# A graph layer pair on eight cores: five split buffers for four, a ring of 16 x1 tiles for 24, and two attention tiles per block as three float32r products

## The chip, the cores and the metric

The kernel runs on all 8 cores of one Trainium2 chip, each core on its own 1,250 of the 10,000 nodes, and the cores exchange nothing. The metric is the device time of the slowest core, in microseconds. Before the change it is 1356.42 us, the median of three runs (1356.1 to 1359.3).

## The reference, cut to what matters

```python
def _L0_gnn_ref(user_feat, item_feat, adj, W_item, b_item, W_user, b_user):
    h = item_feat @ W_item.T + b_item
    b = user_feat @ W_user.T + b_user
    return relu(adj @ h + b)                      # adj is 10000 x 10000, float32

def _L1_gnn_ref(h, adj, W, a):
    Wh = h @ W
    e = leaky_relu(Wh @ a[:128] + (Wh @ a[128:]).T, negative_slope=0.2)
    attention = softmax(where(adj > 0, e, NEG_INF), axis=1)
    return elu(attention @ Wh)

x = layernorm(x + _L0_gnn_ref(x, item_feat, adj, W_item, b_item, W_user, b_user))
x = layernorm(x + _L1_gnn_ref(x, adj, W, a))
```

`x` is 10000 x 128. The second layer needs the rows x1 of every node, so each core computes the first layer for all 10,000 nodes, and the second for its own 1,250 alone. Each core thus reads all 400 MB of `adj`.

## The kernel before, in words

**Blocks and chunks.** The 10,000 nodes are cut into 20 blocks of 512 (one of 272, which is block 2). A block's first layer is a contraction over 79 steps of 128 nodes. Four steps are a chunk: one DMA of 1,024 KB into one of 4 raw buffers (`raw`, `RAW = 4`, in `area_r`). A block has 20 chunks, c = 0 to 19, the last with three steps. Blocks 0 to 2 hold the core's own nodes and run interleaved, chunk by chunk. Blocks 3 to 19 follow one after the other.

**The split.** An fp32 product costs TensorE more than a float32r product, so a chunk is split in two halves, called parts here, of two steps each. ScalarE (ACT) writes the rounded value to `adj_hi` (`split_high`, L947). VectorE (DVE) writes the rest, raw minus hi, to `adj_lo` (`split_low`, L646). There are `SPLIT = 4` pairs of such buffers. TensorE (PE) then makes three float32r products for each step: hi by h_hi (L524), hi by h_lo (L525), and, when the rest is there, lo by h_hi (L529). ACT may write part p only when PE has contracted part p - SPLIT. SyncE loads chunk g only when DVE has split chunk g - 4.

**After a block.** While block k's chunks run, its predecessor is finished: relu on ACT at c = 2 (L968), residual on DVE at c = 3 (L706), four small products on PE at c = 4 (`z_rows`, L560), row statistics on DVE at c = 7, a deviation on ACT at c = 10, scores on DVE at c = 11, the rows x1 on ACT at c = 12 (L990), exponentials on ACT at c = 14, and a product on DVE at c = 15 (L772). `user_term` (L548) is two PE instructions at c = 15. The x1 tiles stand in `area_x`, a ring of `RING = 24` tiles of 128 rows, which also held the item features in the first stage (6 buffers of four tiles). ACT scales them by a column, two tiles at a time, at c = 17 and 18 (`right_factors`, L1017).

**The second layer.** From block 4 on one tile of x1 after another is contracted with the attention weights of the core's 1,250 rows. The table `SLOTS` says after which chunk: after c = 1, 5, 9, 13 and 17 while x1 tiles are there, which gives five tiles in each of blocks 4 to 10, and four (c = 1, 5, 9, 13) in blocks 11 to 18. DVE makes the weights at that chunk (`weigh`: L780 unpacks mask bits, L796 makes 128x1250 weights in one of two buffers `prob`), and PE contracts them behind the same chunk (`attend`, L576): three fp32 matmuls of 512, 512 and 226 columns, each of which is two instructions in the trace. Seven tiles are left for the end.

All of the order is written out by hand: each engine runs one list of chunks, and in it the other work stands at fixed c. Semaphores carry the data dependences.

## Time and profile before

| what | number |
|---|---|
| median of three runs | 1356.42 us |
| the profiled execution | 1357.38 us |
| its span on the slowest core (core 2) | 1355.7 us |
| spans of the eight cores | 1343.8 to 1355.7 us |
| PE busy | 1309.9 us (97%) |
| PE weight loads busy | 996.9 us (74%) |
| DVE busy | 1163.9 us (86%) |
| ACT busy | 995.9 us (73%) |
| DMA, mean over the span | 307 GB/s |

The profile shows one execution on its slowest core. The engine rows give busy time, not need: PE's matmuls overlap in it, so that 97% does not say that PE was the bound. The rate of PE is read from the starts of its instructions in the timeline.

### The profile page before, as it was taken

The page shows a single profiled execution, that of the slowest core. Times are in us where ns is not written, and L with a number is a line of the kernel's source. Part 1 is how long each engine was busy: PE and PEld are TensorE (multiplying, and loading weights), DVE is VectorE, ACT ScalarE, POOL GpSimd, SP SyncE. Part 2 cuts the span into 40 slices and gives each one's busy share as a digit, 9 for nine tenths or more (in the row PEclk, how much of TensorE's full clock was granted, in tenths as well). Part 3 has the DMA queues.
Part 4 walks back from the last instruction along what each step waited for, and adds up shares of the span by engine and source line. Part 5 has one row for each costly group of instructions (what it writes and reads, how often), then busy time and mean ns, then how long its engine had stood idle before and what let it go on. Part 6 is the DMA issues. An engine that isn't in the chain of part 4 may idle for free.

```text
span 1355.7 us, 16119 instructions; the slowest of 8 cores (1343.8 to 1355.7 us)
## 1 busy us (share of the span) xinstructions
PE 1309.9 (97%) x5509; PEld 996.9 (74%) x5509; DVE 1163.9 (86%) x1464; ACT 995.9 (73%) x1213; POOL 103.3 (8%) x136
## 2 busy tenths in 40 slices
PE   5999999999999999999999999999999999999995
PEld 4766757677777777777777777777777777777772
DVE  4898888898988898988888888898888889898986
ACT  5999996777676767676777777676767676767663
POOL 1111110301010101010000101010101010101011
PEclk9999999999999999999999999999999999999998
DMA  7999999999999999999999999999999999999950
GB/s 225 320 319 316 318 296 319 331 324 321 317 310 310 304 326 311 328 319 325 307 327 311 328 315 330 324 328 319 329 322 325 319 314 332 325 330 321 338 196 19
DMA packets 65745, 416.80 MB, mean 307 GB/s; under 512 B 7454, under 2 KB 9600, under 8 KB 19456
## 3 DMA queue, kind: packets, MB, share of 16 engines
q1 hardware_dynamic: 65664, 415.78, 95.2%
q8 instruction: 44, 0.72, 0.2%
q14 instruction: 37, 0.30, 0.1%
HBM read 415.11 MB, written 0.64 MB: 307 GB/s over the span
## 4 chain that ended last, share of the span: by engine, by line
PE 73%; DMA 11%; ACT 8%; DVE 5%; issue 3%; SPq 1%; POOL 0%; DVEq 0%; ACTq 0%
PE bank L524 19%; PE bank L529 19%; PE bank L525 19%; PE bank L576 12%; DMA area_r<-in_adj 10%; ACT adj_hi L947 4%; ACT mask_out L954 3%; DVE adj_lo L646 2%; DVE prob L796 1%; PE bank L560 1%; DMA area_x<-in_item_t 1%; PE bank L548 1%; PE bank L507 1%; ACT area_x L990 0%; ACT h_hi L936 0%
## 5 line engine op out<-in xcount | busy, mean ns | idle before, releaser
L646 DVE TENSOR_TENSOR adj_lo<-area_r,adj_hi 128x1024 fp32r<-128x1024 f32 (+3 forms) x780 | 907.0, 1195 | 153.2 <-ACT adj_hi L947 136.5
L947 ACT CAST adj_hi<-area_r 128x1024 fp32r<-128x1024 f32 (+3 forms) x800 | 771.5, 992 | 316.6 <-PE bank L529 199.1
L524 PE MATMUL bank<-adj_hi,h_hi 128*128 128x512 f32 (+1 forms) x1503 | 618.4, 412 | 3.7 <-ACT adj_hi L947 3.5
L525 PE MATMUL bank<-adj_hi,h_lo 128*128 128x512 f32 (+1 forms) x1503 | 580.4, 387 | 0.0
L529 PE MATMUL bank<-adj_lo,h_hi 128*128 128x512 f32 (+1 forms) x1503 | 468.8, 390 | 5.8 <-DVE adj_lo L646 5.3
L524 PEld LDWEIGHTS bank<-adj_hi,h_hi 128*128 128x128 f32 x1503 | 283.0, 188 | 77.1 <-issue 12.7
L529 PEld LDWEIGHTS bank<-adj_lo,h_hi 128*128 128x128 f32 x1503 | 278.5, 188 | 80.3 <-DVE adj_lo L646 25.5
L525 PEld LDWEIGHTS bank<-adj_hi,h_lo 128*128 128x128 f32 x1503 | 283.1, 188 | 63.6 <-issue 11.1
L576 PE MATMUL bank<-prob,area_x 128*128 128x512 f32 (+2 forms) x474 | 181.9, 521 | 7.9 <-DVE prob L796 4.6
L576 PEld LDWEIGHTS bank<-prob,area_x 128*128 128x128 f32 (+1 forms) x474 | 88.0, 191 | 98.9 <-issue 90.5
L480 POOL TENSOR_TENSOR x_acc<-x_acc,area_x 128x128 f32<-128x128 f32 (+1 forms) x79 | 73.7, 933 | 1067.1 <-ACT area_x L990 1032.8
L796 DVE SCALAR_TENSOR_TENSOR prob<-area_f,c_col,unpacked 128x1250 f32<-128x1250 f32 x79 | 119.8, 1517 | 3.8 <-PE bank L576 3.8
L954 ACT ACTIVATE mask_out<-area_r 128x2048 uint8<-128x2048 f32 (+3 forms) x60 | 94.4, 1574 | 0.0
L507 PE MATMUL bank<-area_r,prob 128*128 128x512 f32 (+1 forms) x114 | 51.7, 535 | 0.9 <-DMA area_r<-in_adj 0.9
L457 POOL TENSOR_TENSOR h_lo<-prob,h_hi 128x512 fp32r<-128x512 f32 (+1 forms) x20 | 26.2, 1310 | 159.3 <-ACT h_hi L936 159.3
L489 PE MATMUL bank<-area_f,area_x 128*128 128x128 f32 x158 | 24.5, 307 | 13.7 <-DMA area_x<-in_item_t 13.7
L489 PEld LDWEIGHTS bank<-area_f,area_x 128*128 128x128 f32 x158 | 22.6, 219 | 14.3 <-issue 10.8
L780 DVE TENSOR_SCALAR unpacked<-packed,bit_of 128x313 uint32<-128x313 uint32 x79 | 33.0, 419 | 0.1
L1017 ACT ACTIVATE area_x<-area_x,ab_col 128x127 f32<-128x127 f32 x79 | 27.2, 391 | 3.8 <-DVE ab_col L772 2.3
L628 DVE TENSOR_TENSOR prob<-bank,x_own 128x512 f32<-128x512 f32 (+1 forms) x20 | 13.5, 677 | 17.2 <-PE bank L489 17.2
L990 ACT ACTIVATE area_x<-bank,row_shift,rstd 128x128 f32<-128x128 f32 x75 | 28.1, 456 | 0.0
L657 DVE SCALAR_TENSOR_TENSOR halves<-mask_out 128x256 uint32<-128x256 uint32 (+1 forms) x60 | 22.3, 372 | 3.8 <-ACT mask_out L954 2.6
(89 smaller groups left out, 331.3 us busy)
## 6 DMA issues: line engine op xcount, KB each, us to landing
area_r<-in_adj SPq DMA_DIRECT2D x361, 1024.0 KB, 8.5
area_r<-in_adj SPq DMA_DIRECT2D x19, 768.0 KB, 7.7
area_r<-in_adj_narrow SPq DMA_DIRECT2D x19, 544.0 KB, 6.8
area_x<-in_item_t SPq DMA_DIRECT2D x19, 256.0 KB, 8.1
x_t<-in_x_t SPq DMA_DIRECT2D x19, 256.0 KB, 9.0
area_r<-in_adj_narrow SPq DMA_DIRECT2D x1, 408.0 KB, 5.2
out<-area_r SPq DMA_DIRECT2D x1, 320.0 KB
out<-area_r SPq DMA_DIRECT2D x1, 256.0 KB
```

The costliest lines, as they stand in the source:

```text
L480: nc.gpsimd.tensor_tensor(x1_acc[0:m, :], x1_acc[0:m, :], x1[0:m, x1_slot(t), :], ALU.add).then_inc(rows_summed, 1)
L489: mm = nc.tensor.matmul(h_banks[g % len(h_banks)][:, i * D:(i + 1) * D], item[:, g % ITEM_RING, i * P:(i + 1) * P], w_item_sb, start=True, ...
L507: nc.tensor.matmul(acc, h_sum[:, c % H_SUMS, s * D:(s + 1) * D], raw[:, g % RAW, s * w:(s + 1) * w], start=c == 0, stop=False).then_inc(wh ...
L524: nc.tensor.matmul(acc, h_hi[:, t, :], mine, start=t == 0 and not has_whole_step(g), stop=False)
L525: nc.tensor.matmul(acc, h_lo[:, t, :], mine, start=False, stop=False)
L529: mm = nc.tensor.matmul(acc, h_hi[:, t, :], adj_lo[:, b, i * w:(i + 1) * w], start=False, stop=False)
L576: mm = nc.tensor.matmul(acc2[n][:, 0:w], x1[0:m, x1_slot(b), :], prob[0:m, b % PROBS, lo:lo + w], start=b == 0, stop=b == STEPS - 1)
L646: nc.vector.tensor_tensor(low[rows, b, 0:n], raw[rows, g % RAW, lo:lo + n], adj_hi[rows, b, 0:n].bitcast(F32), ALU.subtract).then_inc(lo_m ...
L780: nc.vector.tensor_scalar(unpacked[:, b % PROBS, :], packed[:, step // BITS, 0:MASK_WORDS], bit_of[:, step % BITS:step % BITS + 1], None, ...
L796: nc.vector.scalar_tensor_tensor(out=prob[:, b % PROBS, 0:OWN_ROWS], in0=f_row[:, 0:OWN_ROWS], scalar=c_col[:, b:b + 1], in1=unpacked[:, b ...
L947: nc.scalar.copy(adj_hi[:, b, 0:n], raw[:, g % RAW, lo:lo + n]).then_inc(hi_made, 1)
L954: nc.scalar.activation(mask_out[:, g % 2, 0:n * w].rearrange("p (s i) -> p s i", i=w), raw[:, g % RAW, 0:n * width_of(k)].rearrange("p (s ...
```

## The change

There are three edits. `SPLIT` goes from 4 to 5. `RING` goes from 24 to 16, and the item buffers with it from 6 to 4; this and the sharing of `mask_out` and `halves` with `prob_lo` make room for the new tiles. And two tiles per block, those of the slots c = 1 and c = 13 in blocks 4 to 18 (30 tiles in all, `SPLIT_TILES`), are contracted as three float32r products: ACT rounds the x1 tile and the weights one chunk later (`weights_high`), DVE makes the two rests two chunks later (`weights_low`), and PE contracts three chunks later (`attend_split`), that is after c = 4 and c = 16.

```diff
-SPLIT = 4
+SPLIT = 5
-RING = 24
+RING = 16
...
+SPLIT_TILES = [b for g, b in SLOTS.items() if chunk(g)[0] < NB - 1 and chunk(g)[1] in (1, 13)]
+HI_AFTER, LO_AFTER, ATTEND_AFTER = 1, 2, 3
...
+            def attend_split(b):
+                n_split, m = SPLIT_TILES.index(b), rows_of(b)
+                pe.wait_ge(right_lo_made, n_split + 1)
+                pe.wait_ge(weights_hi_made, n_split + 1)
+                for n, (lo, w) in enumerate(L2_COLS):
+                    nc.tensor.matmul(acc2[n][:, 0:w], right_hi[0:m, :], prob_hi[0:m, lo:lo + w], start=b == 0, stop=False)
+                for n, (lo, w) in enumerate(L2_COLS):
+                    nc.tensor.matmul(acc2[n][:, 0:w], right_lo[0:m, :], prob_hi[0:m, lo:lo + w], start=False, stop=False)
+                pe.wait_ge(weights_lo_made, n_split + 1)
+                for n, (lo, w) in enumerate(L2_COLS):
+                    mm = nc.tensor.matmul(acc2[n][:, 0:w], right_hi[0:m, :], prob_lo[0:m, lo:lo + w], start=False, stop=False)
+                mm.then_inc(step_contracted, 1)
...
-                if g in SLOTS:
+                if g in SLOTS and SLOTS[g] not in SPLIT_TILES:
                     attend(SLOTS[g])
+                if SLOTS.get(g - ATTEND_AFTER) in SPLIT_TILES:
+                    attend_split(SLOTS[g - ATTEND_AFTER])
...
+            def weights_low(b):
+                n_split = SPLIT_TILES.index(b)
+                dve.wait_ge(right_hi_made, n_split + 1)
+                if n_split > 0:
+                    dve.wait_ge(step_contracted, SPLIT_TILES[n_split - 1] + 1)
+                nc.vector.tensor_tensor(right_lo[:, :], x1[:, x1_slot(b), :], right_hi[:, :].bitcast(F32), ALU.subtract).then_inc(right_lo_made, 1)
+                dve.wait_ge(weights_hi_made, n_split + 1)
+                nc.vector.tensor_tensor(prob_lo[:, 0:OWN_ROWS], prob[:, b % PROBS, 0:OWN_ROWS], prob_hi[:, :].bitcast(F32), ALU.subtract).then_inc(weights_lo_made, 1)
...
+            def weights_high(b):
+                n_split = SPLIT_TILES.index(b)
+                act.wait_ge(right_made, next(n for n, pair in enumerate(PAIRS) if b in pair) + 1)
+                if n_split > 0:
+                    act.wait_ge(step_contracted, SPLIT_TILES[n_split - 1] + 1)
+                nc.scalar.copy(right_hi[:, :], x1[:, x1_slot(b), :]).then_inc(right_hi_made, 1)
+                act.wait_ge(weights_made, b + 1)
+                nc.scalar.copy(prob_hi[:, :], prob[:, b % PROBS, 0:OWN_ROWS]).then_inc(weights_hi_made, 1)
```

PE's queue before, in block 4 from the end of chunk 1, where tile 0 is contracted (L524, L525 and L529 are a part, L576 the tile):

```order
776 L524 MATMUL bank<-adj_hi,h_hi 128x512
777 L525 MATMUL bank<-adj_hi,h_lo 128x512
778 L529 MATMUL bank<-adj_lo,h_hi 128x512 x2
779 L576 MATMUL bank<-prob,area_x 128x512 x2
780 L576 MATMUL bank<-prob,area_x 128x226
781 L524 MATMUL bank<-adj_hi,h_hi 128x512
```

The tile stands directly behind the chunk at which its weights are made. The same tile in PE's queue of the changed kernel, at the end of chunk 4 of that block (L540 is the old L529, L571 the old L560):

```order
808 L540 MATMUL bank<-adj_lo,h_hi 128x512 x2
809 L571 MATMUL bank<-z_right,y 128x130 x4
810 L599 MATMUL bank<-prob_hi,right_hi 128x512 x2
811 L599 MATMUL bank<-prob_hi,right_hi 128x226
812 L601 MATMUL bank<-prob_hi,right_lo 128x512 x2
813 L601 MATMUL bank<-prob_hi,right_lo 128x226
814 L604 MATMUL bank<-prob_lo,right_hi 128x512 x2
815 L604 MATMUL bank<-prob_lo,right_hi 128x226
816 L535 MATMUL bank<-adj_hi,h_hi 128x512
```

The tile moved behind three more chunks and behind `z_rows`, and it is nine matmuls in place of three. DVE's queue before, from chunk 0 of a block with five tiles to its chunk 5 (a row x4 is two chunks, L780 with L796 is `weigh`, L706 the residual):

```order
462 L646 TENSOR_TENSOR adj_lo<-area_r,adj_hi 128x1024 [waits part_contracted,hi_made] x4
463 L780 TENSOR_SCALAR unpacked<-packed,bit_of 128x313 [waits weights_made]
464 L796 SCALAR_TENSOR_TENSOR prob<-area_f,c_col,unpacked 128x1250 [waits step_contracted,mask_unpacked,columns_made]
465 L646 TENSOR_TENSOR adj_lo<-area_r,adj_hi 128x1024 [waits part_contracted,hi_made] x4
466 L706 TENSOR_TENSOR y<-y,x_t 128x512 [waits relu_done]
467 L646 TENSOR_TENSOR adj_lo<-area_r,adj_hi 128x1024 [waits part_contracted,hi_made] x4
```

And the same stretch of the changed kernel (L672 is the old L646):

```order
478 L672 TENSOR_TENSOR adj_lo<-area_r,adj_hi 128x1024 [waits part_contracted,hi_made] x4
479 L806 TENSOR_SCALAR unpacked<-packed,bit_of 128x313 [waits weights_made]
480 L822 SCALAR_TENSOR_TENSOR prob<-area_f,c_col,unpacked 128x1250 [waits step_contracted,mask_unpacked,columns_made]
481 L672 TENSOR_TENSOR adj_lo<-area_r,adj_hi 128x1024 [waits part_contracted,hi_made] x4
482 L732 TENSOR_TENSOR y<-y,x_t 128x512 [waits relu_done]
483 L831 TENSOR_TENSOR right_lo<-area_x,right_hi 128x128 [waits step_contracted,right_hi_made]
484 L833 TENSOR_TENSOR prob_lo<-prob,prob_hi 128x1250 [waits weights_hi_made]
485 L672 TENSOR_TENSOR adj_lo<-area_r,adj_hi 128x1024 [waits part_contracted,hi_made] x4
```

Two subtractions now stand between the parts of chunk 3 and those of chunk 4. ACT's queue of the changed kernel has two more copies behind the parts of chunk 2 and the relu (L984 is the old L947):

```order
395 L984 CAST adj_hi<-area_r 128x1024 [waits part_contracted,adj_loaded2]
396 L984 CAST adj_hi<-area_r 128x1024 [waits part_contracted]
397 L1005 ACTIVATE y<-bank,b_user_col 128x512 [waits z_rows_ready,part_contracted]
398 L1062 CAST right_hi<-area_x 128x128 [waits step_contracted,right_made]
399 L1064 CAST prob_hi<-prob 128x1250 [waits weights_made]
400 L984 CAST adj_hi<-area_r 128x1024 [waits part_contracted,adj_loaded3]
```

Before, the relu was followed directly by the casts of chunk 3; the copy of the weights now waits there for DVE's `weigh`.

## Rows read from the trace of the kernel before

**Rows 1.** Busy time by stretch, cores 2 and 6: us, then by engine, clock, DMA share, GB/s.

```profile
330.00:790.00 460.00, 459.95 (x1911) 354.95 (x1910) 402.92 (x446) 327.20 (x389) 25.23 (x28) 1.00 0.99 317
790.00:1306.00 516.00, 511.46 (x2149) 397.07 (x2148) 449.06 (x495) 373.20 (x447) 28.85 (x32) 1.00 0.99 325
...
790.00:1306.00 516.00, 515.93 (x2174) 402.51 (x2174) 457.94 (x504) 377.18 (x450) 28.81 (x32) 1.00 0.97 323
```

**Rows 2.** Timeline of PE, core 2, user term: start us, us, engine, line, operation.

```profile
590.70 1.02 PE L548 MATMUL bank<-x_t,w_user_sb 128*128 128x512 f32 x2
...
656.63 1.02 PE L548 MATMUL bank<-x_t,w_user_sb 128*128 128x512 f32 x2
...
788.52 1.02 PE L548 MATMUL bank<-x_t,w_user_sb 128*128 128x512 f32 x2
...
1306.18 1.02 PE L548 MATMUL bank<-x_t,w_user_sb 128*128 128x512 f32 x2
```

**Rows 3.** The same on core 6.

```profile
717.78 1.02 PE L548 MATMUL bank<-x_t,w_user_sb 128*128 128x512 f32 x2
...
783.71 1.02 PE L548 MATMUL bank<-x_t,w_user_sb 128*128 128x512 f32 x2
...
1294.32 1.02 PE L548 MATMUL bank<-x_t,w_user_sb 128*128 128x512 f32 x2
```

**Rows 4.** Timeline of PE, core 2, around chunk 1's tile in block 9.

```profile
607.12 0.62 PE L529 MATMUL bank<-adj_lo,h_hi 128*128 128x512 f32 x2
...
608.25 0.39 PE L525 MATMUL bank<-adj_hi,h_lo 128*128 128x512 f32 x1
608.48 0.62 PE L529 MATMUL bank<-adj_lo,h_hi 128*128 128x512 f32 x2
...
611.96 0.39 PE L529 MATMUL bank<-adj_lo,h_hi 128*128 128x512 f32 x1
```

**Rows 5.** Timeline of PE in the block of 272 columns.

```profile
101.27 0.29 PE L525 MATMUL bank<-adj_hi,h_lo 128*128 128x272 f32 x1
101.40 0.29 PE L524 MATMUL bank<-adj_hi,h_hi 128*128 128x272 f32 x1
```

**Rows 6.** Waits, core 2, 330 to 790 us: us in total, times, longest.

```profile
ACT adj_hi L947 <- PE bank L529: 120.9, 164, 3.6
ACT adj_hi L947 <- DMA area_r<-in_adj: 10.8, 18, 1.4
```

**Rows 7.** Waits, core 2, 790 to 1306 us.

```profile
ACT adj_hi L947 <- DMA area_r<-in_adj: 79.7, 77, 2.1
ACT adj_hi L947 <- PE bank L529: 61.4, 106, 2.5
PE bank L576 <- DVE prob L796: 4.0, 8, 0.8
```

**Rows 8.** Timeline of DVE, core 2, chunks 1 and 2 of block 9.

```profile
604.58 2.36 DVE L646 TENSOR_TENSOR adj_lo<-area_r,adj_hi 128x1024 fp32r<-128x1024 f32 x2 [0.19 <-ACT adj_hi L947]
606.86 0.38 DVE L780 TENSOR_SCALAR unpacked<-packed,bit_of 128x313 uint32<-128x313 uint32 x1
607.15 1.52 DVE L796 SCALAR_TENSOR_TENSOR prob<-area_f,c_col,unpacked 128x1250 f32<-128x1250 f32 x1
608.58 2.36 DVE L646 TENSOR_TENSOR adj_lo<-area_r,adj_hi 128x1024 fp32r<-128x1024 f32 x2
```

**Rows 9.** Groups of instructions, whole span, core 2: busy us, mean ns, idle before.

```profile
L947 ACT CAST adj_hi<-area_r 128x1024 fp32r<-128x1024 f32 x703 | 721.1, 1050 | 314.3 <-PE bank L529 197.4 <-DMA area_r<-in_adj 115.2
L646 DVE TENSOR_TENSOR adj_lo<-area_r,adj_hi 128x1024 fp32r<-128x1024 f32 x703 | 843.7, 1229 | 149.9 <-ACT adj_hi L947 135.2 <-PE bank L529 4.2
L1017 ACT ACTIVATE area_x<-area_x,ab_col 128x127 f32<-128x127 f32 x79 | 27.2, 391 | 3.8 <-DVE ab_col L772 2.3 <-POOL x_acc L480 1.5
L706 DVE TENSOR_TENSOR y<-y,x_t 128x512 f32<-128x512 f32 x19 | 13.0, 684 | 1.8 <-ACT y L968 1.8
```

**Rows 10.** DMA issues: KB each, median us from issue to landing.

```profile
area_r<-in_adj SPq DMA_DIRECT2D x361, 1024.0 KB, 8.5
```

More of the change, by code:

```diff
@@ L211, in two_graph_layers @@
         prob = sb("prob", [P, PROBS, OWN_PAD])
+        prob_hi = sb("prob_hi", [P, OWN_ROWS], F32R)
+        right_hi = sb("right_hi", [P, D], F32R)
+        right_lo = sb("right_lo", [P, D], F32R)
         h_sum = prob[:, :, :].rearrange("p b w -> p (b w)")[:, 0:H_SUMS * CH * D].rearrange("p (b w) -> p b w", b=H_SUMS)
@@ L216, in two_graph_layers @@
         w_item_sb, w_att_sb, w_att_t_sb, drop_last = (area_f[:, i * D:(i + 1) * D] for i in range(4))
-        mask_out = sb("mask_out", [P, 2, CH * IB], U8)
-        halves = sb("halves", [P, 2, IB // 4], U32)
+        with ExitStack() as only_while_packing:
+            mask_out = only_while_packing.enter_context(nc.sbuf_tensor("mask_out", [P, 2, CH * IB], U8))
+            halves = only_while_packing.enter_context(nc.sbuf_tensor("halves", [P, 2, IB // 4], U32))
+        prob_lo = sb("prob_lo", [P, OWN_PAD], F32R)
         nibble = sb("nibble", [P, IB // 4], U32)
@@ L314, in two_graph_layers @@
         weights_made = sem("weights_made")
+        right_hi_made = sem("right_hi_made")
+        right_lo_made = sem("right_lo_made")
+        weights_hi_made = sem("weights_hi_made")
+        weights_lo_made = sem("weights_lo_made")
         step_contracted = sem("step_contracted")
@@ L853, in _ @@
                     weigh(SLOTS[g])
+                if SLOTS.get(g - LO_AFTER) in SPLIT_TILES:
+                    weights_low(SLOTS[g - LO_AFTER])
                 if g >= CHUNKS - 2:
@@ L1055, in _ @@
                     right_factors(RIGHT_SLOTS[g])
+                if SLOTS.get(g - HI_AFTER) in SPLIT_TILES:
+                    weights_high(SLOTS[g - HI_AFTER])
             k = NB - 1
```

## The prediction

> **What bounds the kernel now.** I read the busy time by stretch first, then how long one block takes on two cores, then the waits, and last the timeline of one chunk.
>
> From 330 to 790 us PE is busy 459.95 of 460 us, at a granted clock of 1.00 (the full 2.4 GHz) [rows 1]. Busy time alone would not prove a bound, so look at one block. The user term stands at the same place in every block. On core 2 two of them start at 590.70 and 656.63, 65.93 us apart [rows 2]; on core 6 they start at 717.78 and 783.71, again 65.93 us apart [rows 3]. The slowest core and the fastest have the same period, to the hundredth. In it PE starts one float32r matmul of 512 columns right behind another, six in 1.36 us (607.12 to 608.48), 0.227 us each [rows 4]. So in blocks with five attention tiles PE is the bound, and what it saves comes off the time.
>
> From block 11 on there are four tiles per block. Core 6 goes from 783.71 to 1294.32 in 8 blocks, 63.83 us each [rows 3]. That is one tile less: 65.93 - 63.83 = 2.10. The timeline agrees: from part to part over the tile it is 611.96 - 608.48 = 3.48 us, less 1.36 is 2.12 [rows 4]. Core 2 takes (1306.18 - 788.52) / 8 = 64.71 us for the same blocks [rows 2], 0.88 more. There ACT waits 79.7 us for DMAs, 77 times, where it waited 10.8 us before, and PE waits for the weights, 8 times, once per block [rows 6, 7]. So the late blocks of the slow core are bound by transfers part of the time, at 325 GB/s [rows 1]. But ACT also waits 61.4 us for PE in the same stretch [rows 7]: the need within a block is uneven, and the transfers do not bind all of the time. A transfer takes 8.5 us from issue to landing where a chunk lasts some 3.2 us (64.71 over 20 chunks) [rows 2, 10], so two or three are always under way.
>
> The Trainium skill (Perfetto Trace Analysis, Identifying the Most-Contended Engine) says that matmul busy time says little, and to judge TensorE's headroom by how busy the weight loads are. They are busy 354.95 of 460 us, 77% [rows 1], so by that rule PE would have headroom here; what would follow is the second rival below. The equal periods and the unbroken starts speak against it.
>
> **PE's saving.** A float32r matmul of 512 columns takes 0.227 us from start to start [rows 4], one of 272 columns 0.13 (101.27 to 101.40) [rows 5]. For 226 columns I take 0.11; the bounds are 0.10 (0.227 scaled by columns) and 0.13. Nine matmuls are 3 x (0.227 + 0.227 + 0.11) = 1.69 us, with bounds 1.66 and 1.75. The tile cost 2.10, so each saves 0.41 us (0.35 to 0.44). Two tiles are 0.82 us per block, 30 tiles 12.3 us. Blocks with five tiles would need 65.11, those with four 63.01.
>
> The Trainium skill (TensorE: Matmul & The Clock Gate, Back-to-back issue gap) gives columns / 2.4 + 2.5 ns for a lone warm matmul, 216 ns for 512 and 97 ns for 226 columns; as an estimate by it a tile is 1.59 us and 30 tiles save 15.3. The row has 227 ns for 512, so the row decides.
>
> **What DVE and ACT pay.** DVE gets two subtractions per tile. For 128x1250 the nearest row is L646, 1.229 us for 1024 columns [rows 9]; two back to back take 2.36 [rows 8], so the second adds 1.13 to 1.14. Scaled by columns it is 1.39, at most the 1.52 of L796, which has 1250 columns [rows 8]. For 128x128 the bounds are nothing and the 0.68 of L706, four times as wide [rows 9]; I take 0.2. That is 1.6 us per tile (1.4 to 2.2), 3.2 per block. DVE is busy 402.92 of 460 us, 88% [rows 1]; it goes to 93%.
>
> ACT gets a copy of 128x1250, 1.28 us by the cast's 1.05 for 1024 [rows 9] (at most 1.52), and one of 128x128, near the 0.39 of L1017 [rows 9]: 3.3 us per block. It is busy 71% and waits 120.9 us for PE in those 460 [rows 1, 6], so the work itself is hidden. Its copy waits for `weigh`, with the casts of chunks 3 and 15 queued behind it. DVE has chunk 2 (or 14) to split in the meantime, which takes 2.3 us, longer than the 1.3 of the copy; so DVE does not run dry.
>
> **The lead.** What matters is how far DVE is ahead of PE when the work piles up. In block 9 DVE finishes the second part of chunk 1 at 604.58 + 2.36 = 606.94 [rows 8], and PE uses it at 608.48 [rows 4]: 1.54 us ahead. The limit is the number of buffers: ACT waits for PE. The fifth pair lets ACT start one part sooner, 1.36 us, so the lead becomes about 2.8. Then, up to the first part of chunk 4:
> - `weigh`: the next part ends at 608.58 + 1.22 = 609.80 [rows 8], 2.86 after the last, 1.14 of it its own. It takes 1.72.
> - The attention tile no longer stands there to give DVE 2.1 us. Five parts give back 1.36 - 1.14 = 0.22 each, 1.1.
> - The residual takes 0.65 and the two subtractions 1.6.
>
> 2.8 - 1.72 + 1.1 - 0.65 - 1.6 = -0.07. The lead is used up just when PE reaches `z_rows` and the tile, which refill it. I count 0.15 us of waiting per block, 0 to 0.5 by the bounds. At chunks 13 to 16 there is no residual, and the user term's 0.9 us helps: no wait.
>
> With 0.82 - 0.15 = 0.67, the seven blocks with five tiles (14 split tiles) give 4.7 us.
>
> **The late blocks.** These can give nothing, if 325 GB/s is all that core 2 gets, or 8 x (64.71 - 63.01) = 13.6 us, if the transfers keep up. One more buffer pair bridges 1.36 us of unevenness, and the wait of PE for the weights of chunk 1 goes, since that tile is contracted three chunks later. Against it, all cores ask for more at once, and the stretches without a tile grow to 8 chunks (17 to 4) and 7 (10 to 16). I take 0.3 us per block, near the lower end: 2.4 us.
>
> **The ring and the first stage.** Rows of block k are written at c = 12 of block k + 1 and now wait for 4k - 13 contracted tiles; by then 5k - 12 (blocks with five) or 4k - 2 are done. There is no wait. Item loads run three groups ahead of their use, so four buffers are enough. If either did wait, a transfer's 8.5 us [rows 10] would be the price, once. The fifth pair might give the first stage something; I count nothing.
>
> **The sum.** 4.7 + 2.4 = 7.1 us. The profiled execution took 1357.38 us (span 1355.7 and 1.7 around it); it would take 1350.3. The median of the runs stands 1.0 lower, at 1356.42: 1349.3, so 1349.
>
> **Rivals.**
> 1. *Nothing binds but PE.* The fifth pair takes the late waits too. 30 x 0.41 = 12.3, and 8 x 0.88 = 7.0, less about 1 for the lead: 1338 us. For it: core 6 shows that 63.83 can be held for 8 blocks. Against it: 63.01 asks for 325 x 64.71 / 63.01 = 334 GB/s on core 2, more than these rows show on either core. Chance 0.13.
> 2. *Transfers bind.* With all eight cores faster, DMA-late chunks appear in the early blocks as well, and the late ones stay at 64.7. The saving on PE turns into waits of ACT for DMAs: from 1354.5, where only 2 us are left, to 1356.4. For it: DMA share 0.99 in both stretches [rows 1], and 8.5 us to land [rows 10]. Against it: the early blocks need only 317 x 65.93 / 65.11 = 321 GB/s, and core 2 had 325 later. Chance 0.25; of this 0.05 is the rule on weight loads, with PE no bound at all.
> 3. *DVE becomes late (slower).* If the lead at chunk 1 stays at about 1.5, because ACT is held up by its copies and its wait for `weigh`, then PE waits 1.54 - 1.72 + 1.1 - 0.65 - 1.6, about 1.4 us, at chunk 4 of each block. 15 blocks x 1.4 is 21, less 12.3 is 9 slower: 1365. With the same at chunk 16 it is 1386. It decides from 0.82 us of waiting per block. For it: DVE at 93%, and the attention tile that gave it time is gone from chunks 1 and 13. Against it: ACT's spare time. Chance 0.15.
>
> **How the numbers follow.** The forecast has 0.47, with its own range of 1344 to 1353. The measurement cannot tell less than 0.3%, 4.1 us, from no change. Faster by more than that (under 1352.3): nine tenths of the forecast and all of rival 1, with a little of rival 2, 0.58. Within it: the rest of the forecast and most of rival 2, 0.27. Slower: 0.15. The range leaves out the lower half of rival 1 and the upper half of rival 3: 1339 to 1362.
>
> **What would show it.** Right: user terms of the early blocks 65.1 to 65.4 us apart on all cores; nine matmuls of a tile in 1.7 us; hardly any wait of L540 for L672. Wrong: waits of L540 for DVE at chunks 3 and 4 over 0.8 us per block (rival 3), early periods that differ from core to core with ACT waiting for DMAs (rival 2), or late periods of 63.0 (rival 1). A split tile of 1.9 us or more would take away the saving itself.

## The result and the profile after

The changed kernel takes 1362.99 us in the median (1361.36 to 1364.23, 4 runs), the kernel before 1356.87 beside it. The ratio is 1.0042, with a 95% interval of 1.0028 to 1.0055: slower by 0.4%, where 1349 was forecast and 1362 was the upper end of the range. The profiled execution took 1362.74 us.

The page of the changed kernel, its slowest core, busy us:

```profile
span 1361.0 us, 16475 instructions; the slowest of 8 cores (1342.0 to 1361.0 us)
PE 1304.4 (96%) x5599; PEld 1004.5 (74%) x5599; DVE 1200.1 (88%) x1524; ACT 1025.1 (75%) x1273; POOL 102.5 (8%) x136
```

PE is busy 5.5 us less, DVE 36.2 more and ACT 29.2 more, and the end is 5.3 us later. Where the time went shows in the busy time by stretch and in the user terms of that core, which is core 3:

```profile
330.00:790.00 460.00, 457.55 (x1969) 361.54 (x1968) 424.55 (x478) 344.15 (x421) 25.27 (x28) 1.00 0.99 320
790.00:1306.00 516.00, 504.02 (x2168) 396.18 (x2166) 460.49 (x519) 381.95 (x469) 28.87 (x32) 1.00 0.98 322
```

```profile
326.31 1.02 PE L559 MATMUL bank<-x_t,w_user_sb 128*128 128x512 f32 x2
...
721.01 1.02 PE L559 MATMUL bank<-x_t,w_user_sb 128*128 128x512 f32 x2
786.58 1.02 PE L559 MATMUL bank<-x_t,w_user_sb 128*128 128x512 f32 x2
...
1245.81 1.02 PE L559 MATMUL bank<-x_t,w_user_sb 128*128 128x512 f32 x2
1311.52 1.02 PE L559 MATMUL bank<-x_t,w_user_sb 128*128 128x512 f32 x2
```

Two more user terms of the kernel before, core 2, blocks 4 and 18:

```profile
324.94 1.02 PE L548 MATMUL bank<-x_t,w_user_sb 128*128 128x512 f32 x2
...
1241.60 1.02 PE L548 MATMUL bank<-x_t,w_user_sb 128*128 128x512 f32 x2
```

From block 4's user term to block 11's are seven blocks: 788.52 - 324.94 = 463.58 us before, 786.58 - 326.31 = 460.27 after, 3.3 us less. At 786.58 the slowest core stands 1.9 us ahead of the one before [rows 2]. But the tile of chunk 13, which used to be contracted ahead of the user term of chunk 15, now comes behind it, at chunk 16. So in blocks 4 to 18 the changed kernel still owes one tile at this mark, and in work done it is hardly ahead at block 11. Eight blocks later it stands at 1311.52, 5.3 behind: (1311.52 - 786.58) / 8 = 65.62 us per block, against 64.71. The eighth of these blocks holds the owed tile too; the first seven take (1245.81 - 786.58) / 7 = 65.60, against (1241.60 - 788.52) / 7 = 64.73. PE, busy 511.46 of 516 us there before [rows 1], is busy 504.02, and the rate fell from 325 to 322 GB/s. So the blocks with five tiles got faster, and the late blocks took back more than that. The waits of this core in the late blocks, where [rows 7] has those of before:

```profile
ACT adj_hi L984 <- DMA area_r<-in_adj: 101.2, 93, 2.6
...
ACT adj_hi L984 <- PE bank L540: 32.2, 54, 2.4
PEld bank L540 <- DVE adj_lo L672: 19.5, 22, 1.9
...
PE bank L540 <- DVE adj_lo L672: 10.4, 8, 1.4
```

ACT's wait for DMAs went from 79.7 to 101.2 us, its wait for PE from 61.4 to 32.2, and PE now waits for DVE's rests, a row of PE that did not exist: 8 times, once per block. PE's weight loads wait for them 19.5 us, where it was 0.7. One of these times, in block 15, on DVE, ACT and PE (start us, us, engine, line, operation, idle before):

```profile
998.18 2.36 DVE L672 TENSOR_TENSOR adj_lo<-area_r,adj_hi 128x1024 fp32r<-128x1024 f32 x2 [0.92 <-ACT adj_hi L984]
1000.45 0.38 DVE L806 TENSOR_SCALAR unpacked<-packed,bit_of 128x313 uint32<-128x313 uint32 x1
1000.75 1.51 DVE L822 SCALAR_TENSOR_TENSOR prob<-area_f,c_col,unpacked 128x1250 f32<-128x1250 f32 x1
1002.18 2.35 DVE L672 TENSOR_TENSOR adj_lo<-area_r,adj_hi 128x1024 fp32r<-128x1024 f32 x2
1005.50 2.36 DVE L672 TENSOR_TENSOR adj_lo<-area_r,adj_hi 128x1024 fp32r<-128x1024 f32 x2 [0.96 <-ACT adj_hi L984]
1007.77 0.69 DVE L732 TENSOR_TENSOR y<-y,x_t 128x512 f32<-128x512 f32 x1
1008.38 0.29 DVE L831 TENSOR_TENSOR right_lo<-area_x,right_hi 128x128 fp32r<-128x128 f32 x1
1008.58 1.46 DVE L833 TENSOR_TENSOR prob_lo<-prob,prob_hi 128x1250 fp32r<-128x1250 f32 x1
1009.95 4.63 DVE L672 TENSOR_TENSOR adj_lo<-area_r,adj_hi 128x1024 fp32r<-128x1024 f32 x4
```

```profile
997.09 2.00 ACT L984 CAST adj_hi<-area_r 128x1024 fp32r<-128x1024 f32 x2 [1.28 <-DMA area_r<-in_adj]
1000.61 2.00 ACT L984 CAST adj_hi<-area_r 128x1024 fp32r<-128x1024 f32 x2 [1.52 <-DMA area_r<-in_adj]
...
1003.28 1.24 ACT L1064 CAST prob_hi<-prob 128x1250 fp32r<-128x1250 f32 x1
1004.42 1.99 ACT L984 CAST adj_hi<-area_r 128x1024 fp32r<-128x1024 f32 x2
1007.04 2.00 ACT L984 CAST adj_hi<-area_r 128x1024 fp32r<-128x1024 f32 x2 [0.63 <-DMA area_r<-in_adj]
1010.20 2.00 ACT L984 CAST adj_hi<-area_r 128x1024 fp32r<-128x1024 f32 x2 [1.17 <-DMA area_r<-in_adj]
```

```profile
1001.89 0.61 PE L540 MATMUL bank<-adj_lo,h_hi 128*128 128x512 f32 x2
...
1008.27 0.62 PE L540 MATMUL bank<-adj_lo,h_hi 128*128 128x512 f32 x2
...
1009.41 0.39 PE L536 MATMUL bank<-adj_hi,h_lo 128*128 128x512 f32 x1
1011.22 0.73 PE L540 MATMUL bank<-adj_lo,h_hi 128*128 128x512 f32 x2 [1.42 <-DVE adj_lo L672]
```

DVE ends the second part of chunk 1 at 998.18 + 2.36 = 1000.54, and PE uses it at 1001.89: a lead of 1.35 us. ACT's casts of chunks 1 and 2 (997.09 and 1000.61) both waited for their DMA, so DVE could not be further ahead. DVE then makes the weights, splits chunks 2 and 3, adds the residual, and makes the two rests. The first part of chunk 4 comes from 1009.95 on, and PE stands still for 1.42 us until it is there. It lost time before that, too: from 1001.89 to 1008.27 are four parts, 6.38 us in place of 4 x 1.36 = 5.44. In the mean over all cores and the blocks 11 to 18, the lead at this part of chunk 1 is 1.7 us and the gap at chunk 4 is 1.1; in blocks 5 to 10 they are 2.7 and 0.2.

### The profile page after: what moved, and what is told of

Same layout as the page of the kernel before. It is cut to its first block, busy times and chain, and to the rows that moved or that the text cites. A ratio compares the mean times of both kernels' runs of the same rounds, so it can differ in the third digit from the quotient of the medians.

```text
span 1361.0 us, 16475 instructions; the slowest of 8 cores (1342.0 to 1361.0 us)
## 1 busy us (share of the span) xinstructions
PE 1304.4 (96%) x5599; PEld 1004.5 (74%) x5599; DVE 1200.1 (88%) x1524; ACT 1025.1 (75%) x1273; POOL 102.5 (8%) x136
## 4 chain that ended last, share of the span: by engine, by line
PE 53%; DMA 16%; DVE 11%; ACT 10%; issue 9%; SPq 1%; POOL 0%; DVEq 0%; ACTq 0%
DMA area_r<-in_adj 15%; PE bank L540 15%; PE bank L535 14%; PE bank L536 14%; DVE adj_lo L672 8%; PE bank L587 6%; ACT adj_hi L984 5%; ACT mask_out L991 2%; PE bank L571 1%; ACT prob_hi L1064 1%; DMA area_x<-in_item_t 1%; PE bank L599 1%; PE bank L601 1%; PE bank L604 1%; DVE prob_lo L833 1%
## 5 line engine op out<-in xcount | busy, mean ns | idle before, releaser
L672 DVE TENSOR_TENSOR adj_lo<-area_r,adj_hi 128x1024 fp32r<-128x1024 f32 (+3 forms) x780 | 898.2, 1194 | 120.6 <-ACT adj_hi L984 114.3
L984 ACT CAST adj_hi<-area_r 128x1024 fp32r<-128x1024 f32 (+3 forms) x800 | 761.2, 992 | 290.1 <-DMA area_r<-in_adj 202.9
L540 PE MATMUL bank<-adj_lo,h_hi 128*128 128x512 f32 (+1 forms) x1503 | 472.4, 392 | 20.6 <-DVE adj_lo L672 19.4
L540 PEld LDWEIGHTS bank<-adj_lo,h_hi 128*128 128x128 f32 x1503 | 275.3, 188 | 105.9 <-DVE adj_lo L672 53.5
L587 PE MATMUL bank<-prob,area_x 128*128 128x512 f32 (+1 forms) x294 | 112.2, 519 | 3.1 <-ACT area_x L1055 3.0
L587 PEld LDWEIGHTS bank<-prob,area_x 128*128 128x128 f32 x294 | 55.8, 191 | 55.3 <-issue 48.6
L833 DVE TENSOR_TENSOR prob_lo<-prob,prob_hi 128x1250 fp32r<-128x1250 f32 x30 | 43.7, 1456 | 0.0
L1064 ACT CAST prob_hi<-prob 128x1250 fp32r<-128x1250 f32 x30 | 37.2, 1241 | 0.0
```

The source lines that it names most:

```text
L540: mm = nc.tensor.matmul(acc, h_hi[:, t, :], adj_lo[:, b, i * w:(i + 1) * w], start=False, stop=False)
L587: mm = nc.tensor.matmul(acc2[n][:, 0:w], x1[0:m, x1_slot(b), :], prob[0:m, b % PROBS, lo:lo + w], start=b == 0, stop=b == STEPS - 1)
L672: nc.vector.tensor_tensor(low[rows, b, 0:n], raw[rows, g % RAW, lo:lo + n], adj_hi[rows, b, 0:n].bitcast(F32), ALU.subtract).then_inc(lo_m ...
L833: nc.vector.tensor_tensor(prob_lo[:, 0:OWN_ROWS], prob[:, b % PROBS, 0:OWN_ROWS], prob_hi[:, :].bitcast(F32), ALU.subtract).then_inc(weigh ...
L984: nc.scalar.copy(adj_hi[:, b, 0:n], raw[:, g % RAW, lo:lo + n]).then_inc(hi_made, 1)
L1064: nc.scalar.copy(prob_hi[:, :], prob[:, b % PROBS, 0:OWN_ROWS]).then_inc(weights_hi_made, 1)
```

## The closed loop of raw buffers

A chunk can be loaded only when the split of the chunk four before it has ended. From the landing times of the chunks and the ends of L672 one can therefore work out two durations: from issue to landing, and from landing to the end of the chunk's split, the *hold*. With n raw buffers a chunk takes their sum over n. I took the means over all cores and the 160 chunks of blocks 11 to 18, with the mean block of the eight cores beside it (between the ends of the splits); the last column is the hold less what a landed chunk waits for its first cast, that is the time from the first cast to the end of the split. It holds the work of ACT and DVE, and what they wait for between the two parts.

| kernel | raw buffers | issue to landing | hold | sum / n | block / 20 | hold less wait |
|---|---|---|---|---|---|---|
| before | 4 | 8.41 | 4.46 | 3.22 | 3.21 | 3.85 |
| changed | 4 | 8.20 | 4.77 | 3.24 | 3.24 | 4.37 |

That the sum over n is the block proves nothing by itself: it comes out so wherever a load is issued as soon as its buffer is free, also where PE is the bound and landed chunks wait 2.8 us (3.18 and 3.19 with five raw buffers, five pairs and fp32 tiles, below). What the table shows is which term grew. Landing got no slower, 0.2 us faster even. The hold got 0.3 longer, and the wait in it shorter: from first cast to end of split it is 0.5 us more per chunk. Half of that also stands in the run with five pairs and no split tiles (4.10), so only the other half goes with the added work. That this work holds the raw buffers and so delays the loads is theory A of the experiments. Theory B is that the tiles' new places cost, eight chunks without a tile and then two close together. Theory C is that the transfers had no more to give.

## Experiments

The runs were made on five chips. The kernel before takes 1349 to 1351 us on four of them and 1357 on the fifth; so ratios to the kernel before on the same chip are compared, and the differences that decide were run again side by side on one chip at the end. All runs have 16 x1 tiles in the ring. Each diff is cut, and is against the changed kernel. The early blocks are the mean period of the user terms from block 4 to 11, the late ones that from block 11 to 18; the kernel before has 66.11 and 64.28 in the mean of its cores, the changed kernel 65.62 and 65.06.

**The ring alone.**

```diff
-SPLIT = 5
+SPLIT = 4
...
+SPLIT_TILES = []
```

> The ring of 16 alone: four pairs, all tiles fp32 at their old places. Every theory: no difference, ratio 0.998 to 1.002, so that the gain of the run with five pairs (0.9953) is the fifth pair's. If the smaller ring costs or gives something, that shows here.

Measured: 1.0004 (0.9994 to 1.0013). The ring costs nothing.

**Five pairs alone.**

```diff
+SPLIT_TILES = []
```

> Five pairs of split buffers and the ring of 16, all attention tiles as fp32 at their old places. Theory A (the four raw buffers are a closed loop; what DVE and ACT add between the landing of a chunk and the end of its split slows the loads): nothing is added there and ACT gets to the chunks a little sooner, so early blocks stay at PE's 65.93 us and the late ones of the slow cores go from 64.7 towards 63.8: 1350 to 1356 us. Theory B (the place of the tiles is what costs): the same, since nothing moves. Theory C (the transfers have no more to give in the late blocks): 1356, late blocks unchanged. A time above 1360 would put the loss on the fifth pair or the smaller ring itself.

Measured: 0.9953 (0.9941 to 0.9965), 1344.27 us. The late blocks take 63.6 us on every core (63.7 on one), less than the fastest core of the kernel before, and the early ones 65.74 (two cores average 65.98). Its waits and stretch on its slowest core, 790 to 1306 us:

```profile
ACT adj_hi L984 <- DMA area_r<-in_adj: 87.8, 92, 2.4
...
ACT adj_hi L984 <- PE bank L540: 46.3, 81, 1.9
```

```profile
790.00:1306.00 516.00, 515.82 (x2181) 404.65 (x2180) 454.52 (x504) 373.67 (x449) 28.95 (x32) 1.00 0.96 324
```

ACT waits for DMAs as much as before, and yet PE is busy 515.82 of 516: the fifth pair carries PE over these waits. So theory C is wrong as it stands: the same transfers serve a block in 63.6 us. And the fifth pair alone is a gain of 0.5%, which the split tiles more than undo.

**The tiles with four pairs.**

```diff
-SPLIT = 5
+SPLIT = 4
```

> Four pairs, ring of 16, with the 30 tiles as three float32r products, three chunks later. Theory A: the work lengthens the hold of the raw buffers as in the changed kernel, and with one part less of lead PE waits more at chunks 2 to 4: 1366 to 1375 us. Theory B: also slower than the changed kernel, by about the part of lead that is missing, 1.4 us in 15 blocks at most. If the fifth pair was no help at all it stays at 1363.

Measured: 1.0196 (1.0182 to 1.0209), 1376.98 us, worse than expected. The early blocks take 67.30 us on every core. Its waits, 330 to 790 us:

```profile
ACT adj_hi L984 <- PE bank L540: 96.4, 111, 2.9
...
PE bank L540 <- DVE adj_lo L672: 7.6, 8, 1.1
```

The period is the same on all cores, so this is not transfers. It is the slower rival of the prediction as it was put there: with the lead of four pairs DVE is too late at chunk 4 and again at 14 to 16. In the mean of the early blocks the rest is ready 1.3 to 1.5 us before PE needs it at chunk 1, and at chunks 4, 14 and 16 PE starts on it 0.1 us after it is ready. 67.30 - 65.11 is 2.2 us of waiting per block; the rival's price was 1.4 for one place and 2.8 for both.

**The work alone, and the move alone, with four pairs.** Both also have `SPLIT = 4`. In the first, ACT and DVE make copies and rests that PE does not read; in the second there are no copies and rests, and PE contracts the tiles as fp32 three chunks later.

```diff
-                if g in SLOTS and SLOTS[g] not in SPLIT_TILES:
+                if g in SLOTS:
                     attend(SLOTS[g])
-                if SLOTS.get(g - ATTEND_AFTER) in SPLIT_TILES:
-                    attend_split(SLOTS[g - ATTEND_AFTER])
```

```diff
-                    attend_split(SLOTS[g - ATTEND_AFTER])
+                    attend(SLOTS[g - ATTEND_AFTER])
...
-                    weights_high(SLOTS[g - HI_AFTER])
...
-                    weights_low(SLOTS[g - LO_AFTER])
```

> Four pairs, ring of 16. ACT and DVE make the rounded copies and the rests for the 30 tiles as in the changed kernel, but PE contracts every tile as fp32 at its old place and never reads them. This is the price of the copies and subtractions alone. Theory A: the hold from landing to the end of the split grows by some 0.3 to 0.5 us per chunk in the late blocks, whose period goes from 64.2 to 64.9 or more on the average core; the early ones stay near 65.9 or rise a little: 1361 to 1370 us. Theory B and C: the work lies in idle time of both engines, 1356 to 1358 us.

> Four pairs, ring of 16, no copies and no subtractions: the 30 tiles stay fp32 and are only contracted three chunks later, behind chunks 4 and 16. Theory A: PE's need is unchanged and the hold is not longer, so 1355 to 1359 us. Theory B: the eight chunks without a tile starve PE, and the tiles behind chunks 4 and 5 stand together: late periods of 65 and more, 1362 to 1370 us.

Measured: the work 1.0047 (1.0034 to 1.0060), the move 1.0056 (1.0044 to 1.0068). The late blocks take 64.5 us in both, the early ones 66.1 with the work and 66.35 with the move. With four pairs both cost about the same, neither is hidden, and theories A and B each have a part. The sum of the two is 1%, though, while together they cost 2% in spite of PE's saving: work and move fall on the same lead.

**The same two with five pairs.**

> The changed kernel with five pairs, but PE contracts the 30 tiles as fp32 at their old places and never reads the copies and rests that ACT and DVE make. Against the kernel with five pairs alone (0.9953 of before) this adds the work alone. Theory A (the work holds the raw buffers longer, so the loads start later): the hold from the start of the casts to the end of the split grows as in the changed kernel, late periods rise from 63.6 to 64.3 or more, 0.3% to 0.6% over the five pairs alone: ratio 0.998 to 1.001. Theory B (the places of the tiles cost, the work is hidden): ratio 0.995 to 0.996.

> Five pairs; the 30 tiles stay fp32 and are contracted three chunks later, with no copies and no rests. Against the five pairs alone this adds the move alone. Theory A: ratio 0.995 to 0.997, early periods 65.9. Theory B (eight chunks without a tile, then two tiles one chunk apart): late periods 64.3 or more, ratio 0.999 to 1.003.

Measured: the work 1.0005 (0.9996 to 1.0015), the move 0.9961 (0.9948 to 0.9974). Against 0.9953 for five pairs alone the move costs 0.1%, within the uncertainty, and the work 0.5%. These two ran on one chip, 1350.36 and 1344.40 us. With the fifth pair the places of the tiles no longer matter by themselves; the copies and rests do. With the work the late block is 64.0 us on average and up to 64.4 on single cores, for 63.6, while the early ones stay (65.77 for 65.80): where PE sets the pace the work is hidden, and where the loads do it is not. The hold less wait went from 4.1 to 4.4 us, as theory A has it. But these prices do not add up to the changed kernel: 0.5% and 0.1%, less 30 x 0.35 = 10.5 us that PE saves, would be a gain of some 2 us. The rest is what work and move cost only together; the table of leads below shows where.

**Half the load.** The changed kernel with transfers that can't be late. It leaves out half of the data of each chunk from block 4 on, so its output is wrong; it is there for its time alone.

```diff
+                if k > FIRST:
+                    n, src = n // 2, src[:, 0:n // 2]
                 sp.dma_start(raw[:, g % RAW, 0:n], src).then_inc(adj_loaded[g % RAW], 16)
```

> The changed kernel, but from block 4 on each chunk's DMA moves only the first half of its columns (the rest of the raw buffer keeps older data), so the transfers can never be late. What is left is what PE, ACT and DVE do to each other. If late transfers are what takes the gain (theories A and C), ACT's waits for DMAs vanish and the periods go to 65.1 to 65.4 early and 63.0 to 63.4 late on all cores: ratio 0.985 to 0.990. If it is DVE's lead at chunks 2 to 4 by itself, they stay where they are, 65.3 to 65.9 and 64.5 to 65.3: ratio 0.998 to 1.005.

Measured: 0.9915 (0.9902 to 0.9928), 1338.49 us. The periods are as the first case has them, on all cores: 65.35 early and 63.2 late. The ratio is a little above that case's 0.985 to 0.990. Late transfers thus take 1.5 to 1.9 us per late block in the changed kernel (64.7 to 65.1, by the chip), and the rest is between PE, ACT and DVE.

**Five raw buffers, four pairs, with the tiles.**

```diff
-RAW = 4
+RAW = 5
...
-SPLIT = 5
+SPLIT = 4
```

> Five raw buffers, four pairs, the 30 tiles as three float32r products. With four raw buffers and four pairs the early blocks took 67.5 us on every core, ACT waiting for PE and not for transfers; that is the lead of DVE, which a raw buffer doesn't widen. So early blocks stay at 67.4 to 67.6, late ones go from 65.9 to 65.4 to 65.9, ratio 1.014 to 1.020. If late loads were the cause there too, early blocks fall to 66.5 or less and the ratio to 1.010 or less.

Measured: 1.0093 (1.0080 to 1.0106). The early blocks stay at the 67.30 of four raw buffers, as expected; the late ones go to 65.13 on every core, lower than expected, and so is the ratio, which the other case had at 1.010 or less, though with early blocks of 66.5. There are thus two limits, one behind the other: the raw buffers for the loads, and the pairs for DVE's lead.

**Five raw buffers and five pairs, without split tiles.** There is room for both without the tiles' copies, with two packing buffers moved into `area_f`.

```diff
-RAW = 4
+RAW = 5
...
+SPLIT_TILES = []
...
+        halves = area_f[:, 4 * D:4 * D + IB // 2].bitcast(U32).rearrange("p (h w) -> p h w", h=2)
+        nibble = area_f[:, 4 * D + IB // 2:4 * D + IB // 2 + IB // 4].bitcast(U32)
```

> Five raw buffers and five pairs, all tiles fp32 at their old places (packing buffers moved to make room). Theory A (loads are held back by the four raw buffers): where loads bind, in blocks 0 to 3 and here and there after, a fifth raw buffer lets them start sooner; the late blocks are at PE's need already (63.6), so the gain over five pairs alone is 2 to 6 us: ratio 0.991 to 0.994. Theory C (the transfers give no more): ratio 0.995 as with five pairs alone.

Measured: 0.9913 (0.9900 to 0.9926), 1338.09 us. This version beats both kernels. Its waits from 790 to 1306 us:

```profile
ACT adj_hi L979 <- PE bank L535: 128.9, 185, 2.4
...
ACT adj_hi L979 <- DMA area_r<-in_adj: 2.9, 5, 0.9
```

ACT waits for DMAs 2.9 us where it waited 87.8 with four raw buffers and five pairs. The late blocks gain nothing from that (63.55), as they were at PE's need; the gain is in blocks 0 to 3, where block 3 takes 116.3 us from user term to user term in place of 118.1, and the first user term comes at 131.1 in place of 133.8 (means of the cores, on two chips). Side by side on one chip, below, the user term of block 4 comes 4.3 us sooner and the end 3.8.

**One split tile per block.**

```diff
+SPLIT_TILES = [b for g, b in SLOTS.items() if chunk(g)[0] < NB - 1 and chunk(g)[1] == 13]
```

> The changed kernel with one split tile per block (the one of chunk 13) in place of two. PE saves 0.35 us per block, half. Theory A: half of the work is held against the raw buffers, and chunk 1 keeps its tile, so late blocks lie at 63.3 to 64.0: ratio 0.994 to 0.998. If the loss is all in the tile of chunk 1 (the lead used up at chunk 4), ratio 0.991 to 0.994, better than five pairs alone. If each tile costs the same, ratio 0.999 to 1.001.

Measured: 0.9979 (0.9966 to 0.9992), between five pairs alone and the changed kernel. The ratio is in the first case's band; late blocks 63.4 to 64.4. The loss is not the tile of chunk 1 alone.

**The rests on GpSimd.**

```diff
-                nc.vector.tensor_tensor(prob_lo[:, 0:OWN_ROWS], prob[:, b % PROBS, 0:OWN_ROWS], prob_hi[:, :].bitcast(F32), ALU.subtract).then_inc(weights_lo_made, 1)
+                nc.gpsimd.tensor_tensor(prob_lo[:, 0:OWN_ROWS], prob[:, b % PROBS, 0:OWN_ROWS], prob_hi[:, :].bitcast(F32), ALU.subtract).then_inc(weights_lo_made, 1)
```

> The changed kernel with the two subtractions per tile on GpSimd, which is busy 8%, in place of DVE. Theory A: DVE's part of the added hold goes, so late periods fall towards 63.5 and early ones to 65.1 to 65.3: ratio 0.990 to 0.998. If the two engines' accesses get in each other's way, L672 gets longer than its 1.22 us while GpSimd runs, and the gain is smaller or none: ratio 0.998 to 1.01. Theory B: no change from 1.004.

Measured: 1.0357 (1.0339 to 1.0376), far worse than any theory had it. Two groups of this run (busy us, mean ns), and then one time when both engines work at once, on its slowest core (start us, us):

```profile
L687 DVE TENSOR_TENSOR adj_lo<-area_r,adj_hi 128x1024 fp32r<-128x1024 f32 x703 | 908.0, 1330 | 124.9 <-ACT adj_hi L988 120.0 <-PE bank L555 1.1
L492 POOL TENSOR_TENSOR prob_lo<-prob,prob_hi 128x1250 fp32r<-128x1250 f32 x30 | 98.4, 3281 | 5.2 <-ACT prob_hi L1068 5.0
```

```profile
341.07 7.61 DVE L687 TENSOR_TENSOR adj_lo<-area_r,adj_hi 128x1024 fp32r<-128x1024 f32 x4
...
342.69 3.78 POOL L492 TENSOR_TENSOR prob_lo<-prob,prob_hi 128x1250 fp32r<-128x1250 f32 x1
```

The subtraction takes 3.28 us on GpSimd for 1.46 on DVE, and DVE's own split goes from 1.229 us [rows 9] to 1.330 on the mean of 703. Nearly all of it is in the splits that meet GpSimd's subtractions: four of them take 7.61 us here, where four took 4.63 in the rows of block 15. From 330 us on, 76 of this core's splits overlap one of these subtractions and take 2.12 us on the mean, up to 3.93; the 475 that overlap nothing on GpSimd take 1.215. 703 x 0.1 us is 71 us more on DVE, more than the 52 it was relieved of (43.7 us for 30 rests of the weights, 8.6 for those of the x1 tiles). The Trainium skill (Perfetto Trace Analysis, Optimizing Scalar/DVE Operations) says that the two share an SBUF read port and that moving work between them might not help; these numbers agree, and here it hurt.

**Five and five with the tiles.** All of the changed kernel with a fifth raw buffer; the tiles' copies need the room, so the low part of the first layer's right factor is shortened. The products of the steps above 51 thus read a wrong low part: the run gives a time, and is not a kernel to use as it is.

```diff
-RAW = 4
+RAW = 5
...
-        h_lo = sb("h_lo", [P, STEPS - 1, D], F32R)
+        LOW = 52
+        h_lo = sb("h_lo", [P, LOW + CH, D], F32R)
...
+                        nc.tensor.matmul(acc, h_lo[:, t if t < LOW else t - 26, :], mine, start=False, stop=False)
```

> The changed kernel with a fifth raw buffer. To make room, the low part of the first layer's right factor keeps tiles 0 to 51 alone, and the products of the later steps read tiles 26 lower, in the same number of matmuls of the same shape. Theory A (in the changed kernel the copies and rests hold the four raw buffers longer and delay the loads): with five, the transfers are early and the periods are those of the run with half the load, 65.35 early and 63.2 late on all cores: ratio 0.985 to 0.991, below the 0.9913 of five and five without split tiles or equal to it. Theory C' (faster PE asks for more than the transfers give, 63.2 a block being too much): late periods stay at 64.0 or more, ACT waiting for DMAs, ratio 0.993 to 1.000.

> The changed kernel unaltered, on the chip of the other runs, as the base to compare them with. All theories: ratio 1.0028 to 1.0055 as in its first measurement, if the chip doesn't matter.

Measured: 0.9870 (0.9853 to 0.9888), with the late blocks at 63.3 to 64.0; and the changed kernel again at 1.0042 (1.0027 to 1.0057), as the first time. Both ran on the one chip of these where the kernel before takes 1357 us.

**Four side by side.** On one chip, the kernel before at 1349.15 us:

> Five pairs and the ring of 16 alone, again, beside the changed kernel on one chip. Theory A: 0.7% to 1.1% below the changed kernel. If the tiles cost less on this chip, nearer.

> Five raw buffers and five pairs without split tiles, again. 63.55 us in the late blocks on every core, 0.3% to 0.5% below the run with five pairs alone, more if the transfers of this chip are later.

> Five raw buffers and five pairs with the split tiles (low part of the first layer's right factor shortened as before). Theory A: at or below five and five without split tiles, by up to 30 x 0.35 less 15 x 0.3, some 6 us (0.4%). Theory C' (a block in 63.2 us is more than the transfers give): late blocks 63.4 to 64.0 on the slow cores, level with five and five without split tiles within 0.3%.

> The changed kernel, beside the three others on one chip: 1.003 to 1.007 of before.

| kernel | us | ratio | 95% interval | late block, mean of cores |
|---|---|---|---|---|
| four raw, five pairs, fp32 tiles | 1343.52 | 0.9958 | 0.9944 to 0.9971 | 63.6 |
| four raw, five pairs, split tiles (the changed kernel) | 1352.42 | 1.0024 | 1.0015 to 1.0033 | 64.7 |
| five raw, five pairs, fp32 tiles | 1337.47 | 0.9909 | 0.9895 to 0.9923 | 63.55 |
| five raw, five pairs, split tiles | 1332.47 | 0.9876 | 0.9861 to 0.9891 | 63.2 |

The same split tiles cost 8.9 us with four raw buffers and gain 5.0 with five, on one chip; so it is the raw buffers that decide whether they gain. The changed kernel's 1.0024 lies a little under the 1.003 to 1.007 that was expected, and five pairs alone 0.66% below it, where 0.7% was the least expected. The last kernel's waits from 790 to 1306 us on its slowest core, and three of its user terms:

```profile
ACT adj_hi L988 <- PE bank L544: 66.2, 98, 2.4
ACT adj_hi L988 <- DMA area_r<-in_adj: 45.2, 54, 2.1
```

```profile
1089.41 1.02 PE L563 MATMUL bank<-x_t,w_user_sb 128*128 128x512 f32 x2
...
1152.60 1.02 PE L563 MATMUL bank<-x_t,w_user_sb 128*128 128x512 f32 x2
...
1216.16 1.02 PE L563 MATMUL bank<-x_t,w_user_sb 128*128 128x512 f32 x2
```

The first two user terms are 63.19 us apart; the last two are 63.56 apart, one of the few blocks of this core that are not 63.2. In this kernel issue to landing is 9.17 us and the hold 6.65, of which 1.75 are waiting: (9.17 + 6.65) / 5 is 3.16, the block over 20. On the chip where the kernel before takes 1357 us the same kernel had blocks of up to 64.0 with 10.4 us from issue to landing, so there 63.2 us per block may be near what the transfers can give. No run tests that; that much of theory C stays open.

Where the tiles' price arises shows in DVE's lead over PE in the late blocks: from the end of a part's split to the start of PE's first matmul on it, in us, means over the eight cores and blocks 11 to 18. PE starts on a rest that it waited for 0.1 us after it is ready, so 0.1 is no lead at all. The work alone and the move alone are the runs above, on a chip where the kernel before takes 1349 us as here.

| kernel (five pairs) | second part of chunk 1 | first part of chunk 4 | gap of PE there |
|---|---|---|---|
| four raw, fp32 tiles | 2.4 | 3.2 | 0 |
| four raw, the work alone | 1.9 | 1.0 | 0.07 |
| four raw, the move alone | 2.3 | 0.9 | 0 |
| four raw, split tiles (the changed kernel) | 2.0 | 0.1 | 1.0 |
| five raw, split tiles | 2.7 | 0.1 | 0.02 |

Work and move each take 2.2 to 2.3 us of the lead of 3.2 at chunk 4. One alone fits in it, both do not, and PE stands still. The fifth raw buffer lets DVE start from 2.7 at chunk 1, and then the lead lasts just until PE reaches chunk 4.

## Why the prediction was wrong

**What bounds the kernel: right for the early blocks, half right for the late ones.** With five tiles a block went from 66.11 to 65.62 in the mean of the cores. That is 0.49 of the 0.67 forecast, and 0.31 of it comes with five pairs alone (65.80): so PE's need was below the 65.93 that was read as its need, and the four pairs held it back a little. An equal period on all cores rules out the transfers, but not the pairs; the 67.30 on every core with four pairs and split tiles is a clearer case. That the late blocks of a slow core were bound by transfers "part of the time" was right, but it was taken as a matter of the transfers' rate. It is a matter of when they are allowed to start. The runs had late loads out of the way, and then the block was the same on every core, 63.55 with fp32 tiles. The Trainium skill (Perfetto Trace Analysis, Identifying the Most-Contended Engine) says to judge TensorE's headroom by MFU (the share of the peak arithmetic rate) and by the busy share of the weight loads; by the weight loads alone, busy 77%, PE would have been free, and these runs disagree.

**PE's saving: right, a little too large.** Three matmuls of a product take 0.57 us, and the tile 1.73, where 1.69 was worked out. Rows of core 6 in the changed kernel:

```profile
717.97 0.73 PE L599 MATMUL bank<-prob_hi,right_hi 128*128 128x512 f32 x3
718.54 0.74 PE L601 MATMUL bank<-prob_hi,right_lo 128*128 128x512 f32 x3
719.12 0.73 PE L604 MATMUL bank<-prob_lo,right_hi 128*128 128x512 f32 x3
720.62 0.63 PE L540 MATMUL bank<-adj_lo,h_hi 128*128 128x512 f32 x2
```

From the part before, at 717.51, to 720.62 is 3.11, less 1.36 is 1.75: 0.35 us saved per tile, the lower bound. Thirty tiles are 10.5 us, where 12.3 was counted.

**What DVE and ACT pay: the sizes right, the price wrong.** The rests take 1.46 and 0.29 us, and from start to start 1008.38 to 1009.95 is 1.57, where 1.6 was expected; the copy takes 1.24. But the step said of ACT that "the work itself is hidden", and of DVE that it only eats lead. The run with the work alone and five pairs shows 0.5% for it. Idle time of 25% on ACT and 12% on DVE did not hide it in the late blocks (64.0 for 63.6), because there a longer time between landing and the end of a split delays the load four chunks on. In the early blocks it was hidden (65.77 for 65.80).

**The lead: right where its conditions held.** 0.15 us of waiting per early block was forecast, and a block of 65.26. With transfers out of the way it is 65.35 on all cores. With the 0.35 per tile and the 65.74 of five pairs alone, the need is 65.04, so PE waits 0.3. In the changed kernel the slowest core has (786.58 - 326.31) / 7 = 65.75. The start of the sum, a lead of 2.8 us at chunk 1, held only where PE set the pace (2.7 measured in blocks 5 to 10, and used up at chunk 4, as the sum had it). In the late blocks it was 1.7 on the mean and 1.35 in the rows of block 15: there the fifth pair stands empty, since no chunk has landed that could fill it. Put into the prediction's own sum, 1.35 gives 1.5 us of waiting; 1.42 was measured. That these agree so well is partly luck: in the rows DVE also waits 0.96 us before chunk 3, and PE loses 0.94 before chunk 4, and the sum has neither.

**The late blocks: the step that failed.** "I take 0.3 us per block, near the lower end: 2.4 us" of gain, bounded below by nothing lost. Measured is 65.62 for 64.71 on the slowest core, 0.91 lost per block, 7.3 us over eight (0.87 in the seven blocks with as many tiles as before; 0.78 in the mean of the cores). The lower bound was wrong: it was set for PE's saving alone, and the lead of 2.8 and the hidden work were carried over from the early blocks, where they had been worked out. The third rival (DVE late, 0.15) is what happened in the late blocks, but through the loads, which it did not name; the second (transfers bind) had the waits of ACT right, but not slower than before. The chances gave 0.15 to the side it fell on.

**The ring and the first stage: right.** The ring alone measures 1.0004. The fifth pair is worth more by itself than was counted for it: 0.5%, some 6 us, where 2.4 us was counted for pair and tiles together in the late blocks.

## What to carry to other kernels

A ring of load buffers is a closed loop: time per chunk is issue to landing plus landing to release, over the number of buffers. It tells what a longer hold costs only where landed chunks no longer wait. Work that is put on the releasing engines is then not free, however idle they are on average; look whether landed chunks wait for their consumer before taking idle time as cover. And a lead worked out in a stretch where the consumer sets the pace does not hold in one where the loads do: do the sum again with the lead read from a row of that stretch.

## What was not expected of the hardware

Moving 52 us of subtractions to GpSimd cost DVE 71 us: its splits took 2.12 us in place of 1.215 on the mean, and up to 3.93, while GpSimd made one of them, and were as fast as ever otherwise. And 1024 KB land in a median of 8.5 us, 512 KB in 4.8 us, in one run, the one with half the load. At the 322 GB/s of the changed kernel's late blocks 1024 KB alone would take 3.3 us, by my estimate; the 8.2 us to land are two to three chunks that the ring holds open and that share the transfers.

A gap of PE of 1.0 to 1.3 us on the mean at chunk 4 of each late block stood in three kernels: the changed one, and the two with four pairs and split tiles. The Trainium skill (Perfetto Trace Analysis, Optimization Strategy) says that a gap that repeats for a stretch can mean too few buffers. The runs agree, and show which buffers: with five pairs the fifth raw buffer took the gap to 0.02 us and the late blocks from 64.7 to 63.2, with four pairs a gap of 1.05 stayed.
